# A GNN layer on one core: the high part of the messages, m_hi, made by POOL instead of ScalarE

## The edit

`edge_high` moves from the ACT program to the POOL program, at the same lag and in the same steps. On POOL it stands behind `relative` and ahead of `normalise_edges`; it was the last thing in ACT's step. It is a tensor_scalar with max 0 in place of an activation with Relu. Its waits and its semaphore are the same, besides an increment of `pairs_seen`. Who adds b2 to which block stays.

```diff
@@ the POOL program
+            def edge_high(i, c):
+                p, s = c // 2, c // 2 % M_SLOTS
+                pool.wait_ge(v_loaded[p % V_SLOTS], 16 * WINS * (i * (UP // V_SLOTS) + p // V_SLOTS + 1))
+                at_least(pool, psh_ready, 2 * (pair_no(i, c) - M_SLOTS + 1))
+                pool.sem_inc(pairs_seen, 1)
+                nc.gpsimd.tensor_scalar(m_hi[:, s, :, :], v_t[:, p % V_SLOTS, :, 0:D], 0.0, None, ALU.max).then_inc(hi_ready, 1)
+
@@ POOL's step
                 if (c - RELATIVE_LAG) % 2 == 1:
                     run(relative, i, c, RELATIVE_LAG)
+                if (c - HIGH_LAG) % 2 == 1:
+                    run(edge_high, i, c, HIGH_LAG)
                 run_edges(normalise_edges, i, c, Z_LAG)
@@ the ACT program
-            def edge_high(i, c):
-                p, s = c // 2, c // 2 % M_SLOTS
-                act.wait_ge(v_loaded[p % V_SLOTS], 16 * WINS * (i * (UP // V_SLOTS) + p // V_SLOTS + 1))
-                at_least(act, psh_ready, 2 * (pair_no(i, c) - M_SLOTS + 1))
-                sc.activation(m_hi[:, s, :, :], v_t[:, p % V_SLOTS, :, 0:D], ACT.Relu).then_inc(hi_ready, 1)
-
@@ ACT's step
                 run(bias_relu, i, c, RELU_LAG)
-                if (c - HIGH_LAG) % 2 == 1:
-                    run(edge_high, i, c, HIGH_LAG)
```

## The computation

```python
# x: 100000 x 128 fp32; src, dst: 25000 (dst sorted); edge_attr_128: 25000 x 128
h = jnp.maximum(_layernorm(x, axis=-1), 0.0)
msg = jax.nn.relu(h[src] + edge_attr)
agg = jax.ops.segment_sum(msg, dst, num_segments=x.shape[0])
u = jax.nn.relu(((1.0 + eps) * h + agg) @ W1 + b1)
x = x + u @ W2 + b2
```

## Where the time went without the edit

| | before |
|---|---|
| median of 3 runs | 625.46 us (623.72 to 626.93) |
| the profiled execution | 624.51 us, its span 622.8 us |
| busy PE / PEld | 569.7 us (91%) / 456.1 us (73%) |
| busy DVE | 534.8 us (86%) |
| busy ACT | 569.2 us (91%) |
| busy POOL | 393.4 us (63%) |
| ACT m_hi, 98 instructions | 50.9 us |
| granted PE clock | full in every slice |
| DMA | 162.22 MB, mean 260 GB/s |

### Its profile

The page is one execution under the profiler, slowest core; times in us unless marked ns, Lnnn a source line. Parts: engine busy times, 40 slices in busy tenths (PEclk is TensorE's granted clock), DMA queues, the critical chain, the costliest instruction groups (busy, mean ns, idle before and its releaser), DMA issues.

```text
span 622.8 us, 15742 instructions
## 1 busy us (share of the span) xinstructions
PE 569.7 (91%) x3631; PEld 456.1 (73%) x3631; DVE 534.8 (86%) x1377; ACT 569.2 (91%) x1332; POOL 393.4 (63%) x617
## 2 busy tenths in 40 slices
PE   1008999999999999999999999999999999999997
PEld 0006787788787787887887887877887878878886
DVE  4847999899999899899899899898898898998874
ACT  1575599999999999999999999999999999999993
POOL 7669867757666766766686776766766677632100
PEclk9999999999999999999999999999999999999999
DMA  8467789988989989988888989989889889886424
GB/s 258 141 190 225 234 278 284 298 273 280 292 285 292 301 264 289 295 271 295 282 259 296 301 265 291 292 269 294 285 266 306 284 270 306 262 250 207 128 102 158
DMA packets 123885, 162.22 MB, mean 260 GB/s; under 512 B 19987, under 2 KB 58128, under 8 KB 123852
## 3 DMA queue, kind: packets, MB, share of 16 engines
q10 hardware_dynamic: 53122, 99.67, 48.3%
q1 hardware_dynamic: 64458, 49.32, 26.1%
q0 software_dynamic: 6272, 12.86, 6.9%
HBM read 97.39 MB, written 64.40 MB: 260 GB/s over the span
## 4 chain that ended last, share of the span: by engine, by line
PE 64%; DVE 13%; issue 6%; ACT 6%; POOL 4%; ACTq 3%; DMA 2%; DVEq 0%; SPq 0%; POOLq 0%
PE ps_u L1101 22%; PE ps_o L1111 21%; PE ps_h L1094 10%; PE ps_h L1086 8%; DVE sel L805 4%; DVE stats L634 3%; PE ps_o L1107 2%; ACT hT L976 2%; DVE m_lo L795 2%; ACT m_hi L971 2%; POOL xs_t L508 2%; ACTq L943 1%; ACTq L366 1%; POOL z_t L525 1%; ACT h_t L963 1%
## 5 line engine op out<-in xcount | busy, mean ns | idle before, releaser
L963 ACT ACTIVATE h_t<-x_t,nbias,rstd 128x128 f32<-128x128 f32 x784 | 321.6, 490 | 3.0 <-DVE nbias L784 2.4
L1111 PEld LDWEIGHTS ps_o<-w_sb,uT 128*128 128x128 f32 x1568 | 205.4, 191 | 81.8 <-issue 71.3
L508 POOL DMA_INDIRECT xs_t<-in_x,ind_t x196 | 198.8, 1014 | 41.6 <-issue 37.4
L1101 PE MATMUL ps_u<-hT,w_sb 128*128 128x512 f32 x392 | 207.2, 610 | 5.9 <-ACT hT L976 4.0
L1111 PE MATMUL ps_o<-w_sb,uT 128*128 128x128 f32 x1568 | 206.3, 275 | 0.0
L825 DVE TENSOR_TENSOR o_t<-ps_o,x_t 128x512 f32<-128x512 f32 x196 | 133.5, 681 | 60.9 <-PE ps_o L1111 58.0
L1086 PE MATMUL ps_h<-ident,h_t 128*128 128x128 f32 x784 | 118.6, 274 | 34.6 <-issue 34.6
L634 DVE BATCH_NORM_STATS2 stats<-x_t 128x6 f32<-128x256 f32 x392 | 146.8, 416 | 0.0
L981 ACT ACTIVATE uT<-ps_u,b_sb 128x512 f32<-128x512 f32 x196 | 133.0, 679 | 2.9 <-PE ps_u L1101 2.9
L1094 PE MATMUL ps_h<-sel,m_hi 128*128 128x344 f32 (+1 forms) x392 | 125.4, 334 | 0.3 <-DVE m_lo L795 0.3
L976 ACT ACTIVATE hT<-ps_h 128x512 f32<-128x512 f32 x196 | 115.6, 590 | 5.0 <-PE ps_h L1094 4.7
(11 more groups left out here) (83 smaller groups left out, 252.0 us busy)
## 6 DMA issues: line engine op xcount, KB each, us to landing
out<-o_t ACTq DMA_DIRECT2D x97, 512.0 KB
x_t<-in_x ACTq DMA_DIRECT2D x91, 512.0 KB, 5.5
v_t<-msgs SPq DMA_DIRECT2D x294, 66.0 KB
msgs<-z_t SPq DMA_DIRECT2D x48, 264.0 KB
ea_t<-in_edge_attr SPq DMA_DIRECT2D x48, 256.0 KB, 5.4
xs_t<-in_x,ind_t POOLq DMA_INDIRECT x196, 3.5
x_t<-in_x SPq DMA_DIRECT2D x6, 512.0 KB, 10.1
ind_t<-in_indices SPq DMA_DIRECT2D x43, 4.0 KB, 5.2
```

Source lines behind the costliest of these rows:

```text
L508: pool.indirect_dma_start(out=xs_t[:, slot, j, :], out_offset=None, in_=x, in_offset=bass.IndirectOffsetOnAxis(ap=ind_t[:, slot, 0, j:j + ...
L963: last = sc.activation(h_t[:, c % H_SLOTS, j, :], x_t[:, c, j, :], ACT.Relu, bias=nbias[:, k, o + j:o + j + 1], scale=rstd[:, k, o + j:o + ...
L1101: te.matmul(ps_u[c % 2][:], w1_sb[:], hT[:, c % 4, :], start=True, stop=True).then_inc(psu_ready, 1)
L1111: last = te.matmul(ps[:, 128 * j:128 * j + 128], uT[:, c % 4, 128 * j:128 * j + 128], w2_sb[:], start=(j == 0 and not b2_by_pe(i, c)), sto ...
```

## Forecast, written ahead of the run

The prediction took PE as the floor, with ACT costing time only where PE waits for hT. From 625.5 us it took 8.5 us of those waits, with POOL's added work mostly hidden, giving 617 us, range 609 to 629 us.

## Measured

The edit cost 5.3% of the run time.

The changed kernel takes 658.12 us (656.48 to 660.68), the kernel before took 625.28 us beside it (623.72 to 626.93). The ratio is 1.0529, 95% interval 1.0484 to 1.0573: 5.3% slower, where 1.3% faster was forecast. The profiled execution has a span of 654.7 us against 622.8 us.

What follows compares the result with a forecast made beforehand.

Steps and rivals of the forecast that it cites:

- PE is the floor, and ACT costs time where PE waits for hT: Steady part: PE busy 99.39 of 100 us sets the pace; the up projection's weight loads waited 9.9 us for ACT's hT.
- The gain is 8 to 9 us: Up projection: taking 50.9 us off ACT wins 8 to 9 of PE's 9.9 us of waits for hT.
- POOL's m_hi costs 1.03 us, on the high side: POOL: each of 98 added tensor_scalars of 384 elements takes 1.03 us, read off a line between two measured instructions.
- It fits, narrowly, into the 86 us in which POOL waits, so most delays are swallowed: POOL, 100 to 500 us: some 70 us of added m_hi fit into 86 us of waits for v_t and nbias.
- DVE has 38.5 us of waiting as its reserve: DVE needs m_hi about 3 us after POOL makes it; its 38.5 us of waiting for PE absorb POOL's delays.
- The way to the other side: POOL late, DVE stalls in order for m_hi, PE gets work late: 12.6 us added, about 630 us; slower, chance 0.18.

## Looking back

### Why the prediction was wrong

The forecast was 617 us (609 to 629), faster with a chance of 0.66. Measured were 658.12 us against 625.28 us.

**The main cause.** POOL had no free third: what it gained in work it ran beside DVE's work, and a tensor instruction of 1.2 us on POOL in each pair of blocks made DVE's instructions longer, and POOL's too, until both engines were nearly full. The unchanged kernel with one unused tensor_scalar of this form added on POOL, for which nobody waits, took 650.11 us against 624.4 us; with a pause of nearly the same length in its place, and no tensor instruction, the kernel took 634.18 us against 624.88 us. DVE's sel, an instruction that the change doesn't touch, went from a mean of 416 ns to 512 ns there and to 553 ns in the changed kernel; DVE's busy time went from 534.8 to 588.6 us, 40 of these 54 us in sel. In a changed kernel without its other fault (below) DVE was busy for 97.8% of the stretch from 100 to 500 us.

sel is lengthened in two ways, each worth about half. POOL went from 63% to 83% busy and hardly waits, so its add of b2 now runs when sel comes (30 times, 9 before), and a sel that starts during the add takes 1098 ns, where one that starts with POOL idle takes 391 ns. This part comes with time alone: the kernel with the pause has 32 such cases. The other part is m_hi itself: a sel that starts in a gather and is still running when m_hi starts takes 787 ns (45 cases), where one in any other gather takes 410 ns. Against 400 ns for each sel, the first way costs 22.1 us in the changed kernel and 20.7 us with the pause; the second costs 23.1 us in the changed kernel, 20.6 us with the unused tensor_scalar and nothing with the pause.

The Trainium skill, SBUF — State Buffer, section "Who interferes with whom", states that GpSimd shares a pair of SBUF ports with VectorE, that a tensor_scalar of VectorE in its two-port modes takes that pair, and that whoever comes second waits until the other has finished. The trace agrees where POOL adds b2: in all 30 cases sel ended after the add. The section spares instructions of VectorE with one SBUF input outside those modes, and stats, which reads one tile, kept its 416 ns in both kernels. The trace disagrees for m_hi: the scaling of rstd that started 0.04 us behind m_hi took 530 ns and ended 0.64 us before m_hi did, and the 41 sel that started 0.6 to 0.8 us ahead of m_hi's record ended 0.1 us after its start. The measurement decides: m_hi holds DVE up around its start, not to its end.

**Step by step.** *PE is the floor, and ACT costs time where PE waits for hT.* Right: with m_hi taken from ACT and made by nobody, and ACT's loop kept at its length, the kernel took 614.23 us, and the weight loads' wait for ACT's hT from 100 to 500 us fell from 4.5 to 0.2 us. *The gain is 8 to 9 us.* Its size was slightly low: 11 us, though measured with m_hi left out altogether. *POOL's m_hi costs 1.03 us, on the high side.* Too low: 1.24 us on average, and 1.21 us in most cases. *It fits, narrowly, into the 86 us in which POOL waits, so most delays are swallowed.* This step failed. Time alone nearly fits: with a pause of 1.27 us on average in m_hi's place, but no tensor instruction, the kernel took 634.18 us, 9.3 us more than the kernel before, and a pass of its loop took 70.1 us against 69.7 us. With an unused tensor_scalar there, which holds POOL for 1.39 us, it took 25.7 us more. What I left out is that durations of POOL and DVE depend on one another. The sum took every row's mean as fixed; but sel's 416 ns, z_t's 461 ns and POOL's waits were the means of a POOL that was idle for a third of the time. *DVE has 38.5 us of waiting as its reserve.* The number was right, but DVE's own instructions ate into it: its busy time grew by 54 us over the whole span, and from 100 to 500 us its wait for PE fell to 16.5 us.

*The way to the other side:* POOL late, DVE stalled for m_hi, 630 us. The side was right and the mechanism wasn't: DVE waited 2.8 us in all for m_hi. A tensor_scalar on POOL that nobody waits for, with ACT's work unrelieved, already costs 25.7 us.

**The second loss, which I hadn't thought of.** Taking 27 instructions out of ACT's loop body (326 of its records in a pass, 353 before) made each return to its top cost 2.6 to 2.9 us in place of 0.23 to 0.25 us. With one-column activations in their place the changed kernel took 650.94 us, so this is 7.2 us of its 658.12 us. In the kernel with m_hi made by nobody it is 15 us (629.23 to 614.23 us), more than the whole relief. The Trainium skill, Runtime: NRT & Kernel Launch, section "Instruction fetch mechanics", says that instructions are held in two blocks of 256, that fetching ahead goes on only in sequence, and that a branch to a block that isn't held waits for a DMA. The trace agrees in kind: the kernels with slow returns moved 46 and 47 packets on the instruction queue where the others moved 21 to 24. Why the shorter body is fetched anew and the longer one is not, no run here shows; its place in the program moved too.

**The sum as measured:** 625.3 us, less 11.1 for ACT's relief, plus 36.7 for m_hi on POOL (614.23 to 650.94), plus 7.2 for ACT's returns, is 658.1 us. The middle term holds both ways in which the instruction does harm.

**Left open:** the pause was 0.24 us shorter for four blocks than the tensor instruction's hold on POOL (2.54 against 2.78 us), which is 11.8 us over the 49 groups of four blocks. The kernel with the instruction lost 16.4 us more than the one with the pause. So even if every bit of the missing length reached the end, 4.6 us would be left for the instruction. Lengthening the pause from 2.54 to 4.03 us for four blocks cost 41.4 us for 73 us of POOL's time; at that rate the missing length is worth 6.7 us, an estimate, and the instruction 10. Which of the two engines, DVE or POOL, sets the pace can't be told either. With the unused tensor_scalar DVE is busy for 95.5% of the stretch from 100 to 500 us; POOL is busy for 91.3%, and for 6.1% more it waits for nothing that the profile shows. With two undisturbed m_hi POOL's list would be 11.5 us long for four blocks, an estimate, and the kernel before takes 11.62 us: it fits only as long as nothing on POOL gets longer.

### What to carry to other kernels

Before work goes to POOL, ask what DVE runs beside it: list DVE's tensor_scalar instructions and count POOL's new share as time that they can meet. POOL's idle third was not a free third: with it gone, POOL's other work ran beside DVE's. And when instructions leave or enter a loop body, look at the first gap after each branch: a loop can lose more there than the instructions were worth. A mean duration on the page belongs to the overlap that it was measured in, so a sum that moves work between these two engines needs a margin for both.

### What the hardware showed that I had not expected

- DVE's tensor_scalar on 128x344: 391 ns with POOL idle, 1098 ns when it started in POOL's add of b2, 787 ns when it started in a gather and m_hi came before its end. stats, and the add from PSUM (681 and 675 ns), kept their durations.
- POOL is lengthened as well: its z_t went from 461 to 552 ns, its gathers from 1014 to 1099 ns.
- POOL's tensor_scalar of 128x384 took 1.21 us and its two-input sum of 128x512 took 1.27 us, undisturbed: 3.2 and 2.5 ns for each of a partition's elements, so the instruction with one input was the dearer one.
- A small memset on POOL and the wait for it held POOL for about 1.0 to 1.1 us. With one checked register load more it was 1.09 and 1.45 us, with two 1.68 and 2.35 us (ahead of a z_t and ahead of a gather).
- ACT's return to the top of its loop cost 0.23 us with the loop body as long as in the kernel before, and 2.5 to 2.9 us with 27 instructions fewer.
